# Attention and expert layer on eight cores: where ScalarE copies a pair's sums between its exps

## The edit

At each change of pairs (h even and above 0) the copy used to be made ahead of both exps of step s == 2 of the new pair. It is now made between the two exps of step s == 1. The last products of the old pair are issued in that same step s == 1, behind its two score tiles. The wait of `save` for `pv_done` is as before.

```diff
             for t in range(NSTEP):
                 h, s = divmod(t, STEPS)
-                if s == PV_LAG and h and h % 2 == 0:
-                    save(h // 2 - 1)
                 for half in range(2):
                     n = 2 * t + half
                     act.wait_ge(scores_ready, n + 1)
                     if n >= NPB:
                         act.wait_ge(pv_done, (n - NPB) // 2 + 1)
                     act.activation(probs[:, n % NPB, :], ring(n), ACT.Exp).then_inc(exp_done, 1)
+                    if half == 0 and s == PV_LAG - 1 and h and h % 2 == 0:
+                        save(h // 2 - 1)
                     if half == 0 and s == VISIT and h + 1 < H:
                         read_rows(h + 1)
```

## The computation

```python
xn = layernorm(x)                       # x: (2, 2048, 128)
q, k, v = heads(xn)                     # 16 heads of 8
attn = softmax(q @ k.T / sqrt(8))       # 2048 x 2048 for each head
out = x + (attn @ v) @ out_w.T + out_b + experts(xn)
```

## Baseline

| | us |
|---|---|
| median of 3 runs (lowest, highest) | 206.39 (205.99, 207.67) |
| the profiled execution: its own time | 206.9 |
| its span on the slowest core | 205.1 |
| spans of the eight cores | 201.9 to 205.1 |
| busy: PE, DVE, ACT, POOL | 192.7, 175.2, 163.9, 68.9 |
| exps of the loop (x244), one | 130.6, 0.599 |
| maxima (x128), one | 147.7, 1.218 |

### One profiled run, no edit

One profiled execution on the slowest core, in us unless ns is written; L12 is line 12 of the kernel. 1 busy time (PEld: TensorE's weight loads), 2 busy tenths in 40 slices (PEclk: granted clock), 3 DMA queues, 4 the chain that ended last, 5 costly groups with the idle time before them and its releaser, 6 DMA issues.

```text
span 205.1 us, 4841 instructions; the slowest of 8 cores (201.9 to 205.1 us)
## 1 busy us (share of the span) xinstructions
PE 192.7 (94%) x1763; PEld 75.4 (37%) x1763; DVE 175.2 (85%) x238; ACT 163.9 (80%) x328; POOL 68.9 (34%) x166
## 2 busy tenths in 40 slices
PE   6998989999899999999999999999999999988992
PEld 6753742255233233323333332333233333322351
DVE  4487679979799999999999999999999999955322
ACT  3066643325899999999999999999999999999952
POOL 1541285358414152216313421612262143212003
PEclk9999999999999999999999999999999999999999
DMA  5752349970031404122240000000000000000001
GB/s 129 151 193 58 100 129 298 286 194 11 2 92 30 115 4 123 53 75 66 66 116 4 13 4 3 1 16 1 3 8 12 1 1 16 3 0 17 2 3 51
DMA packets 12780, 12.56 MB, mean 61 GB/s; under 512 B 2484, under 2 KB 11668, under 8 KB 12756
## 3 DMA queue, kind: packets, MB, share of 16 engines
q1 hardware_dynamic: 11588, 12.01, 21.6%
q0 software_dynamic: 1024, 0.11, 0.4%
q10 hardware_dynamic: 144, 0.13, 0.2%
HBM read 7.29 MB, written 4.19 MB: 56 GB/s over the span
## 4 chain that ended last, share of the span: by engine, by line
PE 76%; DMA 7%; issue 5%; ACT 4%; SPq 3%; DVE 2%; POOL 2%; POOLq 0%; ACTq 0%; DVEq 0%
PE psO L917 32%; PE psM L841 18%; PE psE L897 13%; DMA x<-in_x 4%; PE psE L866 3%; SPq L298 2%; PE psO L873 2%; ACT probs L720 2%; PE psE L775 2%; DMA qM<-m_rows 1%; DMA kM<-k_slots 1%; ACT x L709 1%; PE psO L866 1%; POOL qM L445 1%; PE psM L925 1%
## 5 line engine op out<-in xcount | busy, mean ns | idle before, releaser
L566 DVE TENSOR_REDUCE pmax<-psM 128x1 f32<-128x1024 f32 x128 | 147.7, 1218 | 4.7 <-PE psM L841 4.4
L720 ACT ACTIVATE probs<-psE 128x512 f32<-128x512 f32 x244 | 130.6, 599 | 6.4 <-PE psE L897 3.3
L917 PE MATMUL psO<-probs,v_aug 128*30 128x256 f32 x1024 | 81.2, 390 | 2.8 <-ACT x L709 2.7
L897 PE MATMUL psE<-qM,kM 51*128 51x512 bf16 x244 | 50.8, 379 | 1.6 <-ACT probs L720 1.1
L841 PE MATMUL psM<-kM,qM 48*128 48x512 bf16 x256 | 49.9, 386 | 0.8 <-DMA kM<-k_slots 0.6
L445 POOL DMA_DIRECT2D qM<-m_rows x32 | 18.0, 565 | 51.9 <-ACT m_rows L685 51.9
L917 PEld LDWEIGHTS psO<-probs,v_aug 128*30 128x30 f32 x1024 | 20.2, 106 | 38.5 <-issue 23.3
L841 PEld LDWEIGHTS psM<-kM,qM 48*128 48x128 bf16 x256 | 12.3, 92 | 52.7 <-DVE pmax L566 29.6
L897 PEld LDWEIGHTS psE<-qM,kM 51*128 51x128 bf16 x244 | 21.4, 94 | 14.8 <-ACT probs L720 7.7
L412 POOL CAST m_parts<-rowmax 128x4 bf16<-128x4 f32 x16 | 3.0, 186 | 37.1 <-DVE rowmax L572 27.0
L692 ACT ACTIVATE hs<-psE,w_ffn 128x512 f32<-128x512 f32 x6 | 4.0, 686 | 7.7 <-PE psE L866 4.7
(11 more groups left out here) (118 smaller groups left out, 149.9 us busy)
## 6 DMA issues: line engine op xcount, KB each, us to landing
kM<-k_slots SPq DMA_DIRECT2D x32, 96.0 KB, 2.7
qM<-q_slots SPq DMA_DIRECT2D x16, 96.0 KB, 2.8
k_slots<-parts SPq DMA_DIRECT2D x4, 336.0 KB, 3.9
x<-in_x SPq DMA_DIRECT2D x4, 256.0 KB, 6.8
k_slots<-parts SPq DMA_DIRECT2D x4, 224.0 KB, 3.4
w_ffn<-in_w_ffn SPq DMA_DIRECT2D x1, 834.0 KB, 9.9
qM<-m_rows POOLq DMA_DIRECT2D x32, 3.0 KB, 1.7
k_slots<-parts SPq DMA_DIRECT2D x4, 112.0 KB, 3.9
```

The source lines that it names most:

```text
L566: dve.tensor_reduce(pmax[:, h % 2, qt, c:c + 1], psM[:, m % 2, :, :], AX.XY, ALU.max).then_inc(m_done, 1)
L720: act.activation(probs[:, n % NPB, :], ring(n), ACT.Exp).then_inc(exp_done, 1)
L897: pe.matmul(ring(n), kM[rows, h, s * P:(s + 1) * P], qM[rows, h, :], start=True, stop=True).then_inc(scores_ready, 1)
L917: mm = pe.matmul(tiled(psO[32 * g:32 * g + VROWS, 0:HQ]), v_aug[:, key_tile(s, half), h // 2, w0:w0 + VROWS], share(probs[:, (2 * u + half ...
```

## A guess before measuring

The prediction took VectorE to set the loop's pace, hiding six of seven changes. With 0 to 0.3 us saved against 0.1 us lost, it forecast no change: 206.2 us, range 205.3 to 207.3 us.

## Timing with the edit

New time over old: 0.9956, so close to no change.

The median went from 206.12 us to 205.31 us (16 runs each); the ratio, which is not simply that of the two medians, is 0.9956, with a 95% interval from 0.9944 to 0.9968. So the kernel became faster by 0.81 us by the medians (0.39%), and by 0.44% by that ratio: little, but clear of noise, where no change had been forecast. The profiled execution took 205.47 us, with spans from 202.4 to 203.7 us.

What follows compares the result with a forecast made beforehand.

Steps and rivals of the forecast that it cites:

- the last change: Seventh change of pairs, maxima done: ACT waits some 0.2 us for products, earlier scores return about 0.15 us; 0.1 us lost.
- the loop's term: First six changes of pairs: PE starts products some 0.2 us sooner, mostly hidden under VectorE; 0 to 0.3 us saved.
- VectorE sets the pace: Attention loop, 60 to 80 us: VectorE busy 19.93 of 20 us, its maxima running straight through a change of pairs.
- Two gaps of about 0.3 us are exchanged: Around the copy at each change: ACT idles in front of it for the products, not behind it for late scores.
- The strongest way to a slower kernel: At all seven changes ACT keeps a new 0.25 us wait: 1.75 us lost, 208.1 us; slower by over 1%: chance 0.04.

## Looking back

### Why the prediction was wrong

It said that the time would not change, 206.2 us against 206.12 us before; it fell to 205.31 us, 0.81 us less, and the ratio's interval (0.9944 to 0.9968) excludes no change. Its sum had 0 to 0.3 us saved in the loop against 0.1 us lost at the last change of pairs. The traces have 0.39 us saved in the loop, 0.26 us saved at the last change, and 0.11 us behind it that stood in no term. The step that failed is the last change: its sign was wrong, and it is 0.36 us off, where the loop's term is 0.09 us above its upper end.

The main cause: at each change of pairs PE (TensorE) stood still for ScalarE's copy of the old pair's sums, which was queued behind two of its exps (the 128x512 tiles of exponentials) though the products that it copies had ended 0.44 us earlier (0.35 us at the last). The wait was 0.42 us at the first three changes, on most cores 0.15 to 0.39 us at the next three, and 0.55 us at the last, 2.7 us in all; after the change 0.3 us is left, at the last. Of the 2.1 us in the loop VectorE, which shows almost no pause, covered most but not all: 0.39 us came through. At the last change, with VectorE through with the maxima, 0.26 us did. With the copy early at the first six changes alone the kernel took 205.69 us (0.9972 of before, 0.9949 to 0.9996), and the mean span of the cores fell by 0.57 us (standard error 0.07) of the 0.76 us that the whole change brings. With the copy one exp later than before, it took 210.45 us (1.0213 of before): PE's wait grew to 1.04 us at every change, and the loop took 0.65 us more for each.

Step by step:

- *"VectorE sets the pace, so six of the seven changes lie under it, and that path can return perhaps 0.3 us."* The size was near (0.39 us over the six changes), the picture was wrong: VectorE did not run straight through a change. PE needs 1.11 us for a step when nothing holds it (first fence below) and VectorE takes 1.131 us from the start of one maximum to the next, so PE makes up only some 0.02 us in a step. The lag tells of this: the time from the start of a maximum to that of the first exp of the step 15 before the maximum's own. Before, it peaked at 1.50 us behind each of the first three changes and was still 1.17 us at the end of those pairs (core 0). At these changes VectorE lost 0.08 us each, spread over several maxima in pieces too small to leave a gap, and behind the last maximum the exps still came 0.15 us later, together 0.39 us. After the change the lag peaks at 1.25 us and is back at 0.95 to 0.98 us at the end of every pair.
- *What spared the later changes.* Ahead of the fourth, VectorE makes a pause of its own, in both kernels and on all cores: one maximum starts 1.70 us behind the one before it, where 1.33 us is usual at that place (0.3 us of idle time by the record, second fence below). PE catches up in it, the lag before the change falls to a peak of 1.14 us, and PE's wait at the fourth change is 0.16 us (third fence). Not so on core 5, where the exps were 0.3 us late just then: it lost at the later changes too, and its loop took 112.72 us against 112.44 us on the others. The reason for the pause is not known.

The starts of PE's products in the kernel before, over three steps that no copy holds up (start, length, engine, line, operation):

```profile
122.29 0.64 PE L917 MATMUL psO<-probs,v_aug 128*30 128x256 f32 x8
...
123.40 0.64 PE L917 MATMUL psO<-probs,v_aug 128*30 128x256 f32 x8
...
124.51 0.64 PE L917 MATMUL psO<-probs,v_aug 128*30 128x256 f32 x8
```

VectorE's own pause in the kernel before, from the waits between 60 and 180 us (total, times, longest):

```profile
DVE pmax L566 <- DVE rowmax L572: 0.3, 1, 0.3
```

PE's products at the fourth change, before:

```profile
127.21 0.64 PE L917 MATMUL psO<-probs,v_aug 128*30 128x256 f32 x8 [0.16 <-ACT x L709]
```

- *"At the last change ACT waits some 0.2 us for the products, and PE's earlier scores give back 0.15 us: 0.1 us lost."* The wait was right (0.21 us). What came back was mis-sized: 0.30 us at the next late scores and 0.16 us at the row maxima, 0.47 us with small change. So 0.26 us was saved, not 0.1 us lost. This is the step that turned the sign of the end. With the copy early at the last change alone, the stretch around it shows the whole 0.26 us (3.51 against 3.77 us) on all cores, but the time moved by less than its interval (206.15 us, 0.998 to 1.0022).
- *"Two gaps of about 0.3 us are exchanged."* At the loop's changes little was exchanged. The copy starts 0.60 us behind the exp ahead of it where a queued one follows at 0.48 us, so ACT (ScalarE) waits 0.12 us for the products, though its record shows only 3 ns of idle time there (core 3); before, it sat idle for 0.36 us behind the copy.
- *Not in the sum at all:* the row maxima of the last head. Before the change their transfer landed after PE asked for them on 4 of 8 cores, and those took 0.03 to 0.42 us more to the end; after it, on none. Sent a step earlier in the kernel before, they left no spread either, and the time was 205.99 us (0.9977 to 1.0003). Over the cores this is 0.11 us of the gain, by one execution of each kernel; that the early copy brings it about is not shown.
- *"The strongest way to a slower kernel: ACT, with 0.87 us of idle time in 20 us, cannot make up a new wait."* ACT was not that full. An exp is shown as 0.60 us long, but queued ones start every 0.477 us, so a step's two need 0.95 of 1.13 us. Six added copies of 0.29 us on ACT at mid-head left the time at 205.33 us. At the change of pairs the same six cost the loop 0.55 us and made it 205.87 us, as there the reserve is already spent on the copy. PE waited for no copy in that loop: it is lateness at the change that costs, by whichever wait it reaches PE.

On the overlap, the Trainium skill ("ScalarE: Activation LUTs", the section "What ACT_TABLE_LOAD costs") states 186 ns + 0.833 ns an element for an ACTIVATE with immediate scale and bias, by estimate 612 ns for 512 elements, and an overlap of about 93 ns when they follow each other. The trace agrees in the length (600 ns) and has somewhat more overlap, 600 - 477 = 123 ns; the measurement decides.

On the late transfer, the Trainium skill ("DMA: Bandwidth & Descriptors", "Issuing engines are not separate DMA queues") says that transfers started by different engines interleave on the same 16 DMA engines. What these traces show is a transfer of GpSimd beside a 16 KB packet of an instruction queue: the second row transfer of 3 KB took 1.94 to 2.05 us from issue to landing on the 30 traced cores where the packet started ahead of both, and 2.34 to 3.20 us on the 34 where it started behind the first. That the packet is the reason was not isolated, nor what shifts it.

### What to carry to other kernels

Where two engines take nearly the same time for a step, a wait of the second is not hidden just because the first shows no idle time: compare the wait with what the second can make up until the next one (here 16 steps of some 0.02 us and a few pauses of VectorE, against 0.42 us), and follow the lag between them from period to period. Look at every occurrence of a wait and not only at the first: here it went from 0.42 down to 0.15 and up to 0.55 us. Put what another engine waits for in front of queued work as soon as its own input is ready, and put work that nobody waits for far from such a place. Take an engine's fullness from the distance between starts in a queue, not from its busy share.

### What was not expected of the hardware

- ACT's copy of 128x256 takes 0.37 to 0.38 us by its record, but held the next exp up by only 0.25 to 0.27 us (182.27 to 182.52 us before, 181.23 to 181.50 us after); the copy from SBUF to SBUF, recorded as 0.41 us, by 0.29 us.
- The second of the two transfers of the row maxima (3 KB) landed 1.95 to 2.01 us after its issue on all eight cores after the change, and 1.98 to 3.04 us before it, though it was issued 0.47 us behind the same exp on every core.
- The instruction queues show in the DMA view as packets, those of 16 KB in flight for 0.9 to 1.5 us in the loop, about one every 12 us.
